# A Mamba scan on one core: the order of the gate, the mean square, the copies and GpSimd's operations inside a step

## The chip, the cores and the metric

One core of one Trainium2 chip runs the whole program. The metric is the device time of one execution in microseconds (us), taken as the median of several runs. The engines named below are TensorE (PE; its weight loads are PEld), VectorE (DVE), ScalarE (ACT), GpSimd (POOL) and SyncE (SP), which here only issues DMA.

## What is computed

The reference is a chain of four blocks on 16 sequences. The change touches only the first, four Mamba layers over 16 sequences of 64 context tokens and 256 tokens (320 positions, model width 128, inner width 256, 16 states). For one layer and one sequence:

```python
hn  = rmsnorm(h, norm_w)                        # mean of squares over 128 channels
xi, z = split(hn @ ip_w.T, 2)
xi  = silu(causal_conv4(xi) + cb)               # 256 channels
dt, Bm, Cm = split(xi @ xp_w.T, [8, 24])
dt  = softplus(dt @ dtp_w.T + dtp_b)
dA  = exp(dt * A); dBu = dt * Bm * xi           # for each of 16 states
state = dA * state + dBu                        # scan over the positions
y   = sum over states of (state * Cm) + xi * Dp
h   = h + (y * silu(z)) @ op_w.T
```

The rest (a final norm, three attention blocks and two feed-forward blocks) follows after the Mamba part and is the same in both kernels. In the fourth layer only the last 256 positions of y, z and h are needed.

## The kernel before

The function `mamba` runs 64 steps, one for each layer and sequence (STEPS = 4 x 16, n = 16 x layer + sequence). Each step handles both halves of 128 inner channels side by side, so most tiles are 128 x 640 values (2 x 320). Every engine has a program of its own, a loop over n and inside it a loop over the 16 states i. Engines are tied together by semaphores alone, and each engine takes its instructions strictly in the order written. For each state i:

- POOL, `make_dbu` (L550): dbu = dtx x B, into a ring of 4 buffers.
- ACT, `decay` (L382): exp(dt x A) for the next state, two instructions, into one of two PSUM tiles DA.
- DVE, `scan` (L466), then the product with C, `cmul` (L474). For i in BY_POOL = (1, 4, 7, 10) the scan writes to SBUF and POOL makes the product, `multiply` (L558).
- PE, `y_mm` (L242): four matmuls that add the state's product to PY in PSUM.

Beside these, each engine does the stages of other steps at fixed i, from tables written out by hand: `before` (PE), `beside` (ACT), `amid` (DVE). In step n these carry out the preparation of step n + 1 (z, its silu, the logarithm by three `ratio` operations on DVE, softplus on POOL) and of step n + 2 (mean square, norm, convolution `xi_mm`, B, C and dt), and the end of step n - 1 (`gate` L482, `out_mm`, `residual` L488).

Waits that matter here:

- `gate(n-1)` on DVE needs all 16 `y_mm` of step n - 1. It reads PY and sz[(n-1) % 2].
- `dx_mm(n)` on PE, four matmuls that start the sum of step n in PY, needs `gate(n-1)` (semaphore yz). `y_mm(n, 0)` is behind it in PE's queue.
- `copy_z(n+1, h)` on ACT (L359) writes sz[(n+1) % 2], the same buffer, and needs yz >= n, so `gate(n-1)` too; it also needs `z_mm(n+1, h)`. `decay(n, 3)` stands between the two copies in ACT's queue.
- `ms(n+2)` on PE (L187, two matmuls into bank F[0]) needs both copies of z (zraw >= 2(n+2)), since z_mm has used the same banks.
- `scan(n, 4)` writes ring buffer 0 again and needs `y_mm(n, 0)`.
- `norm(n+2)` on ACT needs `ms`, and `normed` on DVE needs `norm`.
- `softplus` on POOL has three parts (L529 lp, L533 dt, L537 dtx); the first needs all three `ratio` operations of step n + 1.

The first lines of the copy and of the mean square, as they stand in both kernels:

```python
def copy_z(n, h):
    after(act, s["yz"], n - 1)
    act.wait_ge(s["z_mm"], n * 2 + (h + 1))
def ms(n):
    pe.wait_ge(s["sq"], n + 1)
    after(pe, s["zraw"], n * 2)
```

Of the kernel before, what the change touches and what calls it, by code (L numbers as in the profile page):

```python
# [42 lines left out]
NQ = len(LOG1P)  # L43
# [9 lines left out]
def mamba(nc, sb, ps, sem, dram, hT, ident, ones_mean, eps, scratch):  # L53
# [4 lines left out]
    STEPS = LAYERS * NB  # L58
# [78 lines left out]
    with nc.Block() as block:  # L137
# [45 lines left out]
        def _(pe):  # L183
# [41 lines left out]
            def z_mm(n, h):  # L225
                pe.wait_ge(s["spread"], n * 4 + 2 * h + 2)
                pe.matmul(F[1 - h][:, used(n):TOK], wi[layer(n) % 2][:, (2 + h) * P:(3 + h) * P],
                          hn[:, TAPS - 1 + used(n):TAPS - 1 + TOK], start=True, stop=True).then_inc(s["z_mm"], 1)
# [28 lines left out]
            def before(n):  # L257

                more, far = n + 1 < STEPS, n + 2 < STEPS
                return {  # L260
                    0: lambda: (z_mm(n + 1, 0) if more else None, z_mm(n + 1, 1) if more else None, dx_mm(n)),
                    3: lambda: ms(n + 2) if far else None,
                    4: lambda: out_mm(n - 1) if n else None,
                    6: lambda: xi_mm(n + 2, 0) if far else None,
                    7: lambda: xi_mm(n + 2, 1) if far else None,
                    9: lambda: (bc_mm(n + 2), dt_mm(n + 2, 0)) if far else None,
                    11: lambda: dt_mm(n + 2, 1) if far else None,
                }

            wdt_mm(0)  # L270
# [23 lines left out]
        def _(act):  # L294
# [70 lines left out]
                    a(sqr[i][:], u[n % 2][:], ACT.Square, bias=shifts[:, i:i + 1]).then_inc(s["sqr"], 1)  # L365

            def lead(n):
                act.wait_ge(s["sqr"], n * NQ + NQ)
                a(sqr[0][:], sqr[0][:], ACT.Identity, bias=shifts[:, NQ:NQ + 1], scale=LOG1P_LEAD).then_inc(s["lead"], 1)

            def decay(n, i):
# [13 lines left out]
            def beside(n):  # L385

                more, far = n + 1 < STEPS, n + 2 < STEPS
                return {
                    0: lambda: square(n + 2) if far else None,
                    1: lambda: copy_z(n + 1, 0) if more else None,  # L390
                    2: lambda: copy_z(n + 1, 1) if more else None,
                    3: lambda: norm(n + 2) if far else None,
                    4: lambda: squares(n + 1, (1,)) if more else None,
                    5: lambda: squares(n + 1, (2,)) if more else None,
                    6: lambda: squares(n + 1, (3,)) if more else None,
                    7: lambda: lead(n + 1) if more else None,
                    8: lambda: silus(n + 2 if far else None, n + 1) if more else None,
                    10: lambda: bc_ev(n + 2) if far else None,
                    11: lambda: spread(n + 2, 0) if far else None,
                    12: lambda: spread(n + 2, 1) if far else None,  # L400
                    13: lambda: decay_of_dt(n + 2) if far else None,
                    14: lambda: squares(n + 2, (0,)) if far else None,
                }

            nc.scalar.preload_act_table_set("natural_log_exp_and_others")
# [18 lines left out]
            for n in range(STEPS):  # L424
                todo = beside(n)
                for i in range(NS):
                    if i + 1 < NS:
                        decay(n, i + 1)
                    elif n + 1 < STEPS:
                        decay(n + 1, 0)  # L430
                    if i in todo:
                        todo[i]()
                    if i == 9 and new_layer(n):
                        layer_vectors(new_layer(n))
                        wdt_ev(new_layer(n))

        @block.vector
        def _(dve):
            v = nc.vector

            def normed(n):
                dve.wait_ge(s["rstd"], n + 1)
                after(dve, s["z_mm"], n * 2)
                v.scalar_tensor_tensor(hn[:, TAPS - 1:], hT[:, n % NB, :], vec[layer(n) % 2][:, V_NORM:V_NORM + 1],  # L444
                                       F[0][:, :TOK],
                                       ALU.mult, ALU.mult).then_inc(s["hn"], 1)

            def log1p(n):
                dve.wait_ge(s["lead"], n + 1)
                after(dve, s["lp"], n)  # L450
                left = sqr[0]
                for i in range(1, NQ):
                    after(dve, s["ratio"], n * (NQ - 1) + i - 1)
                    v.scalar_tensor_tensor(ratio[:], sqr[i][:], LOG1P[i][1], left[:], ALU.add,
                                           ALU.mult).then_inc(s["ratio"], 1)
                    left = ratio

            def scan(n, i):
                dve.wait_ge(s["dA"], n * NS + (i + 1))
                dve.wait_ge(s["dbu"], n * NS + (i + 1))  # L460
                x = DA[i % 2][:, :UNIT + TOK]
                h = x
                if i in BY_POOL:
                    after(dve, s["y_mm"], n * NS + i - RING + 1)
                    h = st[i % RING][:, :UNIT + TOK]
                v.tensor_tensor_scan(h, x, dbu[i % RING][:, :UNIT + TOK], 0.0, ALU.mult, ALU.add).then_inc(s["scan"], 1)  # L466

            def cmul(n, i):
                if all(k in BY_POOL for k in range(i - i % CHUNK, i)):
                    dve.wait_ge(cl[i // CHUNK], 16 * (n + 1))  # L470
                after(dve, s["y_mm"], n * NS + i - RING + 1)
                dve.wait_ge(s["scan"], n * NS + (i + 1))
                t = used(n)
                v.tensor_tensor(STH[i % RING][:, :, t:TOK], DAH[i % 2][:, :, t:TOK],  # L474
                                bcast(Cb[i // CHUNK][:, i % CHUNK, t:], 1, HALF), ALU.mult).then_inc(s["cmul"], 1)

            def gate(n):
                dve.wait_ge(s["y_mm"], n * NS + NS)
                after(dve, s["out_mm"], n)
                dve.wait_ge(s["sz"], n + 1)  # L480
                t = used(n)
                v.tensor_tensor(yz[:, :, t:], PY[:, :, t:TOK], sz[n % 2][:, :, t:], ALU.mult).then_inc(s["yz"], 1)  # L482

            def residual(n):
                dve.wait_ge(s["out_mm"], n + 1)
                t = used(n)
                h = hT[:, n % NB, t:]
                v.tensor_tensor(h, h, F[1][:, t:TOK], ALU.add).then_inc(s["res"], 1)  # L488

            def amid(n):  # L490

                more, far = n + 1 < STEPS, n + 2 < STEPS
                return {
                    0: lambda: gate(n - 1) if n else None,
                    5: lambda: normed(n + 2) if far else None,
                    6: lambda: residual(n - 1) if n else None,
                    9: lambda: log1p(n + 1) if more else None,
                }

            for g in range(2):  # L500
                v.memset(DA[g][:, TOK:UNIT], 0.0).then_inc(s["zeros"], 1)
            v.memset(hn[:, 0:TAPS - 1], 0.0).then_inc(s["zeros"], 1)
            for i in range(NQ):
                v.memset(shifts[:, i:i + 1], LOG1P[i][0]).then_inc(s["shifts"], 1)
            v.memset(shifts[:, NQ:NQ + 1], LOG1P_LEAD * LOG1P[0][1]).then_inc(s["shifts"], 1)
            dve.wait_ge(s["zeros"], 3)
            dve.wait_ge(s["wts"], 16 * W_DMAS)
            normed(0)
            log1p(0)
            normed(1)  # L510
            for n in range(STEPS):
                todo = amid(n)
                if n % NB == NB - 2 and layer(n) + 1 < LAYERS:
                    dve.wait_ge(s["wts"], (layer(n) + 2) * 16 * W_DMAS)
                for i in range(NS):
                    scan(n, i)
                    if i in todo:
                        todo[i]()
                    if i not in BY_POOL:
                        cmul(n, i)  # L520
            gate(STEPS - 1)
            residual(STEPS - 1)

        @block.gpsimd
        def _(gp):
# [37 lines left out]
            conv_weights(0)  # L563
            for part in range(3):
                softplus(0, part)
            for n in range(STEPS):
                for i in range(NS):
                    make_dbu(n, i)
                    if i - 2 in BY_POOL:
                        multiply(n, i - 2)  # L570
                    if 11 <= i < 14 and n + 1 < STEPS:
                        softplus(n + 1, i - 11)
                    if i == 7 and new_layer(n):
                        conv_weights(new_layer(n))

# [1141 lines left out]
```

## Time and profile before

| | before |
|---|---|
| median of 3 runs | 4833.95 us (4833.05 to 4834.81) |
| the profiled execution | 4835.54 us, span 4833.8 us |
| mean granted clock of TensorE | 0.951 |
| DVE busy over the span | 3557.1 us, 74% |
| DVE busy, 720 to 1360 us (inside the Mamba part) | 581.12 of 640 us |
| ACT busy there | 438.46 us |
| PE busy there | 529.48 us |
| POOL busy there | 543.85 us |
| mean step, layers 1 to 3 (gates at 111.59 and 2036.83 us, 47 steps) | 40.96 us |
| mean step, layer 4 (gates at 2036.83 and 2614.14 us, 15 steps) | 38.49 us |

The Mamba part takes the first 2650 us or so of the span. Its step is the unit of everything below: a microsecond a step is some 62 us in all. In the timeline the steps repeat closely, so one step read row by row stands for the others. A row's start is when the instruction began to run, and its length covers all the instructions that the view has merged into the row. Consecutive instructions of one engine overlap by about 0.1 us, so the distance between starts is what one costs.

### The profile page before, as it was taken

Reading aid. Unit: us, or ns where it says so; the run is one execution under the profiler, and the core shown is the slowest. Engines: PE = TensorE matmul, PEld = TensorE weight load, DVE = VectorE, ACT = ScalarE, POOL = GpSimd, SP = SyncE. Lnnn points to the kernel's source line nnn. Section 1 sums busy time; section 2 is a strip of 40 time slices with the busy share of each in tenths; the row PEclk is TensorE's granted clock in tenths of the full one; section 3 lists DMA queues with packets and bytes.
Section 4 is the critical chain, followed back from the end, with each engine's and each line's share of the span. In section 5 each row is a group of like instructions: output and inputs, shape, how many; then the busy total and the mean of one; then the engine's idle time right before and its main releaser. Section 6 shows DMA issues by size and latency. Waiting matters only on the chain. (4 is left out here: it accounts for less than half of the span.)

```text
span 4833.8 us, 60981 instructions
## 1 busy us (share of the span) xinstructions
PE 4234.3 (88%) x18792; PEld 2778.4 (57%) x18792; DVE 3557.1 (74%) x4593; ACT 3080.5 (64%) x6924; POOL 2954.8 (61%) x2190
## 2 busy tenths in 40 slices
PE   6888888888888888877776999999999999999998
PEld 3455445554455555555554666777766467777664
DVE  4999999999999999999998565555556355555563
ACT  5666666666666666677775556666655366666553
POOL 4888888888888888888887233444423044444230
PEclk8999999999999999999998999999999999999999
DMA  4333333333343333333332000000000000000000
GB/s 145 134 131 127 130 127 137 129 132 132 127 139 131 132 127 127 131 143 136 133 138 92 18 0 16 1 1 1 1 7 0 18 16 1 1 1 1 7 0 18
DMA packets 88520, 361.81 MB, mean 75 GB/s; under 512 B 11424, under 2 KB 18496, under 8 KB 88224
## 3 DMA queue, kind: packets, MB, share of 16 engines
q1 hardware_dynamic: 88224, 358.23, 20.8%
q8 instruction: 141, 2.31, 0.2%
q14 instruction: 155, 1.27, 0.1%
HBM read 353.47 MB, written 4.72 MB: 74 GB/s over the span
## 5 line engine op out<-in xcount | busy, mean ns | idle before, releaser
L242 PE MATMUL banks<-st,ident 128*128 128x320 f32 (+1 forms) x4096 | 1333.9, 462 | 485.1 <-POOL st L558 268.1
L550 POOL TENSOR_TENSOR dbu<-dtx,Bb 128x640 f32<-128x640 f32 x1024 | 1555.0, 1548 | 0.2
L242 PEld LDWEIGHTS banks<-st,ident 128*128 128x128 f32 x4096 | 785.7, 202 | 976.2 <-DVE st L474 379.6
L382 ACT ACTIVATE banks<-dt,aneg 128x320 f32<-128x320 f32 x2048 | 1000.4, 521 | 524.2 <-DVE st L474 512.1
L466 DVE TENSOR_TENSOR_SCAN banks<-banks,dbu 128x641 f32<-128x641 f32 x768 | 1143.4, 1489 | 146.0 <-POOL dbu L550 86.2
L1260 POOL TENSOR_TENSOR pb_s<-pb_s,rc_s 128x512 f32<-128x512 f32 x512 | 521.3, 1039 | 703.1 <-DVE rc_s L1222 703.1
L474 DVE TENSOR_TENSOR st<-banks,Cb 128x640 f32<-128x640 f32 (+1 forms) x768 | 606.4, 790 | 57.8 <-DVE banks L466 0.5
L1217 DVE TENSOR_REDUCE nmx_s<-banks 128x2 f32<-128x512 f32 x512 | 317.8, 682 | 348.7 <-PE banks L1049 348.7
L1174 ACT ACTIVATE pb_s<-banks,nmx_s 128x256 f32<-128x256 f32 x1024 | 469.4, 484 | 112.7 <-DVE nmx_s L1217 112.7
L558 POOL TENSOR_TENSOR st<-st,Cb 128x640 f32<-128x640 f32 (+1 forms) x256 | 376.3, 1470 | 226.4 <-DVE st L466 225.0
L1228 DVE COPY pT_s<-banks 128x512 f32<-128x512 f32 x512 | 341.3, 676 | 183.7 <-PE banks L1063 183.5
L938 POOL TENSOR_TENSOR pb_x<-pb_x,rc_x 128x1024 f32<-128x1024 f32 x96 | 182.5, 1901 | 373.6 <-DVE rc_x L885 373.6
L466 DVE TENSOR_TENSOR_SCAN st<-banks,dbu 128x641 f32<-128x641 f32 x256 | 379.7, 1483 | 0.0
L202 PE MATMUL banks<-hn,wconv 128*128 128x320 f32 x1024 | 301.8, 438 | 3.5 <-DVE hn L444 3.5
L1025 PE MATMUL banks<-hn_s,weights 128*128 128x256 f32 x1024 | 258.7, 396 | 4.4 <-ACT hn_s L1151 4.4
L1049 PE MATMUL banks<-QK_s 64*128 64x256 f32 x2048 | 257.1, 391 | 0.0
L1063 PE MATMUL banks<-ident,pb_s 128*128 128x128 f32 x2048 | 247.1, 273 | 3.1 <-ACT pb_s L1174 2.3
L1077 PE MATMUL banks<-pT_s,V_s 128*64 128x256 f32 x2048 | 249.3, 385 | 0.0
L202 PEld LDWEIGHTS banks<-hn,wconv 128*128 128x128 f32 x1024 | 196.8, 192 | 86.2 <-DVE hn L444 5.3
L1063 PEld LDWEIGHTS banks<-ident,pb_s 128*128 128x128 f32 x2048 | 231.2, 141 | 19.4 <-issue 4.3
L1049 PEld LDWEIGHTS banks<-QK_s 64*128 64x128 f32 x2048 | 188.2, 187 | 68.3 <-issue 48.6
L1025 PEld LDWEIGHTS banks<-hn_s,weights 128*128 128x128 f32 x1024 | 186.1, 192 | 67.9 <-issue 47.2
(147 smaller groups left out, 6367.3 us busy)
## 6 DMA issues: line engine op xcount, KB each, us to landing
Bb<-scratch SPq DMA_DIRECT2D x256, 640.0 KB, 3.8
Cb<-scratch SPq DMA_DIRECT2D x256, 640.0 KB, 3.8
scratch<-bcf SPq DMA_DIRECT2D x64, 40.0 KB, 3.4
hT<-in_xT SPq DMA_DIRECT2D x1, 2048.0 KB, 9.0
cwb<-in_cw SPq DMA_DIRECT2D x8, 256.0 KB
out_xT<-hT SPq DMA_DIRECT2D x8, 256.0 KB, 2.1
wi<-in_wi SPq DMA_DIRECT2D x4, 256.0 KB
weights<-in_L_qT SPq DMA_DIRECT2D x1, 512.0 KB, 4.0
```

The lines of the kernel that those rows point to most:

```text
L202: mm = pe.matmul(F[h][:, :TOK], wconv[layer(n) % 2][:, k, h * P:(h + 1) * P], hn[:, k:k + TOK], start=(k == 0), stop=(k == TAPS - 1))
L242: mm = pe.matmul(PY[:, h, used(n):TOK], ident[:], STH[i % RING][:, h, used(n):TOK], start=False, stop=(i == NS - 1))
L382: e = a(DAH[i % 2][:, h, :TOK], dt[n % 2][:, h, :], ACT.Exp, scale=aneg[layer(n) % 2][:, h, i:i + 1])
L466: v.tensor_tensor_scan(h, x, dbu[i % RING][:, :UNIT + TOK], 0.0, ALU.mult, ALU.add).then_inc(s["scan"], 1)
L474: v.tensor_tensor(STH[i % RING][:, :, t:TOK], DAH[i % 2][:, :, t:TOK], bcast(Cb[i // CHUNK][:, i % CHUNK, t:], 1, HALF), ALU.mult).then_in ...
L550: gp.tensor_tensor(DBUH[i % RING][:, :, :TOK], dtx[n % 2][:], bcast(Bb[i // CHUNK][:, i % CHUNK, :], 1, HALF), ALU.mult).then_inc(s["dbu"], 1)
L558: gp.tensor_tensor(h, h, bcast(Cb[i // CHUNK][:, i % CHUNK, t:], 1, HALF), ALU.mult).then_inc(s["pmul"], 1)
L1025: mm = pe.matmul(W[i][:, k * SEQ:(k + 1) * SEQ], w[x][:, p * P:(p + 1) * P], hn[n % 2][:], start=True, stop=True)
L1049: mm = pe.matmul(S[2 * i + e][:, t * SEQ:(t + 1) * SEQ], qk[at, 0, t * P:(t + 1) * P], qk[at, 1, :], start=True, stop=True)
L1063: mm = pe.transpose(S[h][:, k * SEQ + t * P:k * SEQ + (t + 1) * P], pb[g % 2][h][:, t, k * P:(k + 1) * P], ident[:])
L1174: a(pb[g % 2][h][:, t, :], S[h][:, t * SEQ:(t + 1) * SEQ], ACT.Exp, bias=nmx[g % 2][h][:, t:t + 1], accum_out=sm[g % 2][h][:, t:t + 1]).th ...
L1260: gp.tensor_tensor(x, x, bcast(rc[g % 2][h][:], 2, SEQ), ALU.mult).then_inc(s["pn"], 1)
```

## The change

Nothing is computed differently; instructions are put in another order within their own engine's queue.

```diff
@@ PE, before(n)
-                    0: lambda: (z_mm(n + 1, 0) if more else None, z_mm(n + 1, 1) if more else None, dx_mm(n)),
-                    3: lambda: ms(n + 2) if far else None,
+                    0: lambda: (z_mm(n + 1, 0) if more else None, z_mm(n + 1, 1) if more else None,
+                                ms(n + 2) if far else None, dx_mm(n)),
                     4: lambda: out_mm(n - 1) if n else None,
                     6: lambda: xi_mm(n + 2, 0) if far else None,
                     7: lambda: xi_mm(n + 2, 1) if far else None,
-                    9: lambda: (bc_mm(n + 2), dt_mm(n + 2, 0)) if far else None,
-                    11: lambda: dt_mm(n + 2, 1) if far else None,
+                    9: lambda: (bc_mm(n + 2), dt_mm(n + 2, 0), dt_mm(n + 2, 1)) if far else None,
@@ ACT
             def lead(n):
-                act.wait_ge(s["sqr"], n * NQ + NQ)
+                act.wait_ge(s["sqr"], n * NQ + 1)
@@ ACT, beside(n)
-                    3: lambda: norm(n + 2) if far else None,
-                    4: lambda: squares(n + 1, (1,)) if more else None,
+                    3: lambda: squares(n + 1, (1,)) if more else None,
+                    4: lambda: norm(n + 2) if far else None,
...
-                    10: lambda: bc_ev(n + 2) if far else None,
-                    11: lambda: spread(n + 2, 0) if far else None,
-                    12: lambda: spread(n + 2, 1) if far else None,
-                    13: lambda: decay_of_dt(n + 2) if far else None,
-                    14: lambda: squares(n + 2, (0,)) if far else None,
+                    9: lambda: bc_ev(n + 2) if far else None,
+                    10: lambda: spread(n + 2, 0) if far else None,
+                    11: lambda: spread(n + 2, 1) if far else None,
+                    12: lambda: decay_of_dt(n + 2) if far else None,
+                    13: lambda: squares(n + 2, (0,)) if far else None,
@@ ACT, loop (at i == 9 the vectors of a new layer now come ahead of the table's entry)
-                    if i in todo:
-                        todo[i]()
                     if i == 9 and new_layer(n):
                         layer_vectors(new_layer(n))
                         wdt_ev(new_layer(n))
+                    if i in todo:
+                        todo[i]()
@@ DVE, amid(n)
-                    0: lambda: gate(n - 1) if n else None,
+                    2: lambda: gate(n - 1) if n else None,
@@ POOL
+                    3: lambda: multiply(n, 1),
+                    6: lambda: multiply(n, 4),
+                    9: lambda: multiply(n, 7),
+                    13: lambda: (softplus(n + 1, 0) if more else None, multiply(n, 10),
+                                 softplus(n + 1, 1) if more else None),
+                    14: lambda: softplus(n + 1, 2) if more else None,
...
                     make_dbu(n, i)
-                    if i - 2 in BY_POOL:
-                        multiply(n, i - 2)
-                    if 11 <= i < 14 and n + 1 < STEPS:
-                        softplus(n + 1, i - 11)
+                    if i in todo:
+                        todo[i]()
```

POOL's order near the end of a step was dbu 11, softplus 0, dbu 12, multiply 10, softplus 1, dbu 13, softplus 2, dbu 14, dbu 15. It becomes dbu 11, dbu 12, dbu 13, softplus 0, multiply 10, softplus 1, dbu 14, softplus 2, dbu 15.

## Rows read from the trace of the kernel before

**Rows 1.** The page's part 1, and from part 5 the group of POOL's dbu.

```profile
PE 4234.3 (88%) x18792; PEld 2778.4 (57%) x18792; DVE 3557.1 (74%) x4593; ACT 3080.5 (64%) x6924; POOL 2954.8 (61%) x2190
...
L550 POOL TENSOR_TENSOR dbu<-dtx,Bb 128x640 f32<-128x640 f32 x1024 | 1555.0, 1548 | 0.2
```

**Rows 2.** Waits, 200 to 2100 us: who waited for whom, us, times, longest.

```profile
POOL lp L529 <- DVE ratio L454: 113.9, 47, 2.5
...
DVE banks L466 <- POOL dbu L550: 56.9, 74, 1.0
...
DVE banks L466 <- ACT banks L382: 38.7, 65, 1.1
```

**Rows 3.** Timeline of DVE, one step: start, us, line, count [idle before <- releaser].

```profile
519.79 1.49 DVE L466 TENSOR_TENSOR_SCAN banks<-banks,dbu 128x641 f32<-128x641 f32 x1
...
522.79 1.48 DVE L466 TENSOR_TENSOR_SCAN st<-banks,dbu 128x641 f32<-128x641 f32 x1
524.19 1.48 DVE L466 TENSOR_TENSOR_SCAN banks<-banks,dbu 128x641 f32<-128x641 f32 x1
...
526.51 1.49 DVE L466 TENSOR_TENSOR_SCAN banks<-banks,dbu 128x641 f32<-128x641 f32 x1
...
528.84 1.48 DVE L466 TENSOR_TENSOR_SCAN st<-banks,dbu 128x641 f32<-128x641 f32 x1
530.93 1.50 DVE L466 TENSOR_TENSOR_SCAN banks<-banks,dbu 128x641 f32<-128x641 f32 x1 [0.60 <-ACT banks L382]
...
541.17 1.71 DVE L454 SCALAR_TENSOR_TENSOR ratio<-sqr 128x640 f32<-128x640 f32 x1
542.92 1.69 DVE L454 SCALAR_TENSOR_TENSOR ratio<-sqr,ratio 128x640 f32<-128x640 f32 x2
...
545.25 1.49 DVE L466 TENSOR_TENSOR_SCAN st<-banks,dbu 128x641 f32<-128x641 f32 x1
...
552.30 1.50 DVE L466 TENSOR_TENSOR_SCAN banks<-banks,dbu 128x641 f32<-128x641 f32 x1 [0.88 <-POOL dbu L550]
...
555.31 1.50 DVE L466 TENSOR_TENSOR_SCAN banks<-banks,dbu 128x641 f32<-128x641 f32 x1 [0.57 <-POOL dbu L550]
...
562.67 0.82 DVE L482 TENSOR_TENSOR yz<-banks,sz 128x640 f32<-128x640 f32 x1 [1.19 <-PE banks L242]
```

**Rows 4.** Timeline of DVE: the gates that bound the layers.

```profile
111.59 0.82 DVE L482 TENSOR_TENSOR yz<-banks,sz 128x640 f32<-128x640 f32 x1
...
2036.83 0.82 DVE L482 TENSOR_TENSOR yz<-banks,sz 128x640 f32<-128x640 f32 x1 [1.01 <-PE banks L242]
...
2614.14 0.67 DVE L482 TENSOR_TENSOR yz<-banks,sz 128x512 f32<-128x512 f32 x1
```

**Rows 5.** Timeline of all engines, 300 to 346 us.

```profile
304.65 2.50 PE L242 MATMUL banks<-st,ident 128*128 128x320 f32 x4 [2.52 <-POOL st L558]
...
317.77 1.34 PE L235 MATMUL banks<-xi,diag 128*128 128x320 f32 x4
...
319.40 0.42 ACT L359 ACTIVATE sz<-banks 128x320 f32<-128x320 f32 x1
...
319.88 0.98 ACT L382 ACTIVATE banks<-dt,aneg 128x320 f32<-128x320 f32 x2
...
321.58 2.42 PE L242 MATMUL banks<-st,ident 128*128 128x320 f32 x8 [1.38 <-POOL st L558]
```

**Rows 6.** Timeline of DVE and POOL, 250 to 268 us: a step with a new layer's weights.

```profile
254.24 1.31 DVE L454 SCALAR_TENSOR_TENSOR ratio<-sqr 128x640 f32<-128x640 f32 x1
255.59 2.90 DVE L454 SCALAR_TENSOR_TENSOR ratio<-sqr,ratio 128x640 f32<-128x640 f32 x2
...
253.31 3.63 POOL L550 TENSOR_TENSOR dbu<-dtx,Bb 128x640 f32<-128x640 f32 x2
```

**Rows 7.** Timeline of layer 4, 2268 to 2307 us: PE's D products there.

```profile
2268.05 1.13 PE L235 MATMUL banks<-xi,diag 128*128 128x256 f32 x4
```

**Rows 8.** Windows: us, busy of PE, PEld, DVE, ACT, POOL, granted clock, DMA.

```profile
304.00:308.00 4.00, 3.35 (x7) 2.27 (x8) 2.99 (x4) 0.98 (x2) 4.00 (x4) 0.57 0.48 164
```

More of the change, by code:

```diff
@@ L565, in _, with beside @@
                 softplus(0, part)
+            def beside(n):
+                more = n + 1 < STEPS
+                return {
+                    3: lambda: multiply(n, 1),
[4 more added lines that the diff above has]
+                    14: lambda: softplus(n + 1, 2) if more else None,
+                }
             for n in range(STEPS):
+                todo = beside(n)
                 for i in range(NS):
                     make_dbu(n, i)
-                    if i - 2 in BY_POOL:
-                        multiply(n, i - 2)
-                    if 11 <= i < 14 and n + 1 < STEPS:
-                        softplus(n + 1, i - 11)
+                    if i in todo:
+                        todo[i]()
                     if i == 7 and new_layer(n):
```

## The prediction

> **What bounds the kernel now.** I read the page's parts 1 and 2 first: PE is 88% busy over the whole span, DVE 74% [rows 1]. That share mixes stages. In the Mamba part, the only one that the change touches, DVE is the busiest, so I turned to DVE's timeline of one step and its waits. There DVE is in front of everything: scan follows scan, and it stops in only four places. In the step from 519.79 us, scan 5 waits for ACT's decay, scans 13 and 14 for POOL's dbu, and the next gate, at 562.67, for PE's last y_mm [rows 3]. The waits view says that this is the pattern: between 200 and 2100 us (46 steps) scans waited 56.9 us for POOL and 38.7 us for ACT, 139 waits, three a step and 2.06 us a step [rows 2]. POOL's own lateness has a source: it waits 2.5 us in each step for DVE's three ratio operations before it may start softplus [rows 2]. A wait costs DVE a little more than its idle time, as the overlap of neighbours is lost too: scan 5 starts 2.09 us after scan 4, where 1.40 (scan 1 to scan 2) is the distance without a wait, so 0.69 is lost. A scan with its product takes 2.32 (scan 2 to 3); scan 13 to 14 takes 3.01, which loses 0.68, and scan 13 itself loses 1.00 by the same reckoning (its 0.88 idle and the overlap) [rows 3]. A step in which the gate doesn't wait takes 40.20 us, a step with the wait 41.35. The mean over 47 steps is (2036.83 - 111.59) / 47 = 40.96, and (2614.14 - 2036.83) / 15 = 38.49 in layer 4 [rows 4]. So the gate's wait costs 0.76 a step on average. The most that this change could win is 0.69 + 1.00 + 0.68 + 0.76 = 3.13 us a step, 7.6% of it.
>
> **What each part removes.** With `norm` behind decay 5, that decay no longer waits for the mean square: -0.69. The gate behind scan 2 comes 3.6 us later, and PE's last y_mm, even when slow, is done by then: -0.76. POOL makes dbu 12 and 13 while it used to wait for the ratios, then softplus 0, multiply 10, softplus 1 and dbu 14: five operations of 1.5 us [rows 1] of which dbu 14 ends some 2 us before scan 14 wants it: -1.68. bc_ev, spread and the rest moved one place earlier on ACT run in gaps; the first needs bc_mm, and ACT then waits for product 9 anyway. dt_mm(1) moved to i = 9 stands ahead of y_mm 9, which nobody wants for four states. lead's shorter wait, the squares moved to i = 3 and the new layer's vectors (three steps) cost nothing: their cover is ACT's waits for products, and uncovered they would cost under 0.4 a step (half a copy of 0.42 [rows 5]) either way. SP's loads wait for dbu and products of the same states as before, and are wanted a step later: nothing.
>
> **What the POOL order adds.** The ratio operations read two SBUF tiles each, as does POOL's dbu. In the usual step the first ratio meets POOL's dbu 11 and takes 1.71, and the other two, with POOL idle, 1.69 together [rows 3]. In the steps with a new layer's weights POOL is 2.4 us late and still has a dbu to make behind the first ratio: then the two dbu take 3.63 instead of 3.05, and the last two ratios 2.90 [rows 6]. So one dbu more in between costs DVE 2.90 - 1.69 = 1.21, and the two engines take turns. In the new order dbu 12 and dbu 13 are both ready, at that very place in every step. I charge two turns: +2.44, bounds 1.2 (one turn) and 3.0 (two whole dbu of 1.5). The Trainium skill, "SBUF — State Buffer", section "SBUF: two separate sides", states that DVE operations with two SBUF inputs and GpSimd operations hold a shared port pair exclusively for a whole instruction; the trace agrees (1.21 for one dbu), and by its rule each turn would be the whole of the other's operation. This eats most of what the dbu waits gave back.
>
> **What the gate's new place adds.** Offsets from scan 0, clock of PE full. Scan 1 at 2.33, scan 2 at 3.73, gate 5.13 to 5.95 (0.82 [rows 4]). Now `copy_z(n+1, 0)` waits for that gate, as it overwrites the z that the gate reads; before, it started at 319.40 while the gate had released PE at 317.77 [rows 5], and didn't wait for it. Decay 3 is queued behind it. Copy from 6.0 (0.42), decay 3 from 6.4 to 7.4 (0.98), second copy to 7.75 [rows 5]. Scan 3 starts at 7.4, not 6.6. PE: ms needs both copies, so it starts at 7.8, and dx_mm and y_mm 0, which scan 4 needs, are behind it. That is 10 matmuls; 8 take 2.42 [rows 5], 10 some 2.9. They end at 10.65, and scan 4 starts at 10.7. In the profile scan 4 is at 528.84 - 519.79 = 9.05 [rows 3]. So +1.65. Behind scan 4 the step is as before: y_mm 1 to 3, out_mm and xi_mm are all wanted late enough, and the longer ratios cover silu.
>
> Sum with the clock full: 1.65 - 0.69 - 0.76 - 1.68 + 2.44 = +0.96 a step, 41.92.
>
> **The clock.** In that new chain PE sits idle from z_mm's end (y_mm 15 and z_mm, eight matmuls of 2.42 together from 0.1, so 2.6) to 7.8, over 5 us. In the trace an idle time of half that is followed by a fall: after 2.52 idle, y_mm 10 takes 2.50 for its four matmuls instead of 1.34 [rows 5], and the granted clock there is 0.57 on average, the engine being at 1.2 GHz for most of it [rows 8]. Of 45 such waits in layers 1 to 3, 37 are followed by four matmuls at the lower level and the other 8 by a partly slow group. Today this costs little, for nobody wants y_mm 10 soon. In the new order the slow matmuls are just those that scan 4 waits for. At the lower level a matmul costs 0.29 more ((2.50 - 1.34) / 4). All ten slow: +2.7 (0.27 each in a row); only about five, as in a short fall: +1.4. I take +2.0, near the middle, as some steps meet two falls in a row and some one: 43.9 a step. In layer 4 products have 256 columns and the D products take 1.13 instead of 1.34 [rows 5, 7]; the same chain gives 38.49 + 1.2 with the clock full (there scan 5 waits less today) and some 1.5 for the clock: 41.2.
>
> Total: 47 x (43.9 - 40.96) = +138; 15 x (41.2 - 38.49) = +41; +179 on the profiled execution of 4835.5, which stands 1.6 above the median, so 4833.95 + 179 = **5013 us**.
>
> **Rivals.**
> 1. The chain, but the clock holds or is back by 7.8 us: 47 x 0.96 + 15 x 1.2 = +63, so 4897 us. For it: ms alone is short, and not every idle time ends in a full fall (8 of 45). Against: 37 of 45.
> 2. The chain and the clock as forecast, but POOL gets in between the ratios once only: 62 x 1.21 = 75 less, 4938 us. For it: only single turns are shown. Against: dbu 13 is queued behind dbu 12 just as dbu 11 was behind dbu 10 there [rows 6].
> 3. All ten matmuls slow in every step, in layer 4 too: 62 x 0.7 = +43, 5056 us.
> 4. The other side: faster. The mechanism is POOL's order: if dbu 12 and 13 don't hold up the ratios (DVE keeps the port through its three operations), 62 x 2.44 = 151 falls away, and with the clock holding the result is 4897 - 151 = 4746 us. It decides when the ratio stretch stays at 3.4 us and the gate chain costs under 2.2 a step. Rows 6 speak against it.
> 5. That the order makes no difference, copies finding the gate done: excluded by the semaphore, as the copy needs yz >= n and the gate is behind scan 2.
>
> **How the numbers follow.** Forecast 0.52; rival 1 0.18; rival 2 0.12; rival 3 0.11; rival 4 and a mix near no change 0.07. The range takes in rivals 1, 2 and 3 with the lower bound of the clock's cost: 4890 to 5060. A measurement of this kernel can tell 0.2% (10 us) from no change; slower by more 0.93, within 0.02, faster 0.05.
>
> **What would show it.** Right: in DVE's timeline no idle time before scans 5, 13 and 14 nor the gate; an idle time before scan 3 (released by ACT, about 0.8) and before scan 4 (released by PE's y_mm, 1 to 3.5); ratios that take about 5.8 us together; copy_z waiting for DVE's gate in ACT's rows and ms for ACT's copy in PE's; the four matmuls of dx_mm at 2.1 instead of 1.1 to 1.3. Wrong: three ratios in 3.4 us (then rival 4), ms, dx_mm and y_mm 0 in 2.9 us together (rival 1), or a new wait at scan 10 or 11, if xi_mm's delay reached silu and the decays behind it, which would add to the time.

## The result and the profile after

The changed kernel takes 5042.15 us (median of 4 runs, 5038.14 to 5044.92) against 4833.53 us for the kernel before (4 runs): a ratio of 1.0431, 95% interval 1.0419 to 1.0443, slower by 208.6 us. The forecast was 5013 us, range 4890 to 5060. The profiled execution took 5044.92 us, its span 5043.1. The engines run the same number of instructions, and the lost time is inside the Mamba part, as the steps below show.

The page after, part 1, and its group of POOL's dbu (they answer to [rows 1]):

```profile
PE 4227.0 (84%) x18792; PEld 2801.2 (56%) x18792; DVE 3694.1 (73%) x4593; ACT 3083.8 (61%) x6924; POOL 3029.9 (60%) x2190
...
L549 POOL TENSOR_TENSOR dbu<-dtx,Bb 128x640 f32<-128x640 f32 x1024 | 1624.7, 1618 | 0.1
```

DVE is busy 137 us longer with the same 4593 instructions, and POOL's dbu takes 1618 ns on average, not 1548. Both go with the two engines holding each other up at the ratio operations, which the rows below show.

Timeline of DVE after, the gates that bound the layers (they answer to [rows 4]):

```profile
116.67 0.81 DVE L481 TENSOR_TENSOR yz<-banks,sz 128x640 f32<-128x640 f32 x1
...
2202.54 0.81 DVE L481 TENSOR_TENSOR yz<-banks,sz 128x640 f32<-128x640 f32 x1
...
2827.22 0.67 DVE L481 TENSOR_TENSOR yz<-banks,sz 128x512 f32<-128x512 f32 x1
```

A step is (2202.54 - 116.67) / 47 = 44.38 us in layers 1 to 3, where it was 40.96, and (2827.22 - 2202.54) / 15 = 41.65 in layer 4, where it was 38.49. That is 47 x 3.42 + 15 x 3.16 = 208 us; the first gate is 5 us later and what follows the last of these gates some 4 us shorter, and the span grew by 209.3.

Waits of DVE after, 200 to 2100 us (who waited for whom, us in total, times, longest us; they answer to [rows 2]), then those of ACT and PE that are new:

```profile
DVE st L465 <- PE banks L242: 140.9, 43, 3.5
DVE banks L465 <- ACT banks L381: 31.2, 49, 0.6
DVE banks L465 <- POOL dbu L549: 1.9, 3, 0.7
```

```profile
ACT sz L358 <- DVE yz L481: 108.4, 43, 2.5
```

```profile
PE banks L187 <- ACT sz L358: 218.1, 43, 5.2
```

POOL's waits have gone (56.9 to 1.9 us), as has the gate's. In their place stands one chain, once in each of the 43 steps of this stretch: the copy of z waits for the gate, the mean square for the copy, and scan 4 for PE. One step of DVE's timeline after (it answers to [rows 3]):

```profile
822.03 1.49 DVE L465 TENSOR_TENSOR_SCAN banks<-banks,dbu 128x641 f32<-128x641 f32 x1
...
825.79 1.47 DVE L465 TENSOR_TENSOR_SCAN banks<-banks,dbu 128x641 f32<-128x641 f32 x1
827.18 0.81 DVE L481 TENSOR_TENSOR yz<-banks,sz 128x640 f32<-128x640 f32 x1
...
829.36 1.50 DVE L465 TENSOR_TENSOR_SCAN banks<-banks,dbu 128x641 f32<-128x641 f32 x1 [0.65 <-ACT banks L381]
...
835.18 1.50 DVE L465 TENSOR_TENSOR_SCAN st<-banks,dbu 128x641 f32<-128x641 f32 x1 [3.39 <-PE banks L242]
836.59 1.48 DVE L465 TENSOR_TENSOR_SCAN banks<-banks,dbu 128x641 f32<-128x641 f32 x1
...
846.80 1.70 DVE L453 SCALAR_TENSOR_TENSOR ratio<-sqr 128x640 f32<-128x640 f32 x1
848.54 4.12 DVE L453 SCALAR_TENSOR_TENSOR ratio<-sqr,ratio 128x640 f32<-128x640 f32 x2
852.58 0.81 DVE L473 TENSOR_TENSOR st<-banks,Cb 128x640 f32<-128x640 f32 x1
853.32 1.48 DVE L465 TENSOR_TENSOR_SCAN st<-banks,dbu 128x641 f32<-128x641 f32 x1
...
859.39 1.49 DVE L465 TENSOR_TENSOR_SCAN banks<-banks,dbu 128x641 f32<-128x641 f32 x1
861.73 1.49 DVE L465 TENSOR_TENSOR_SCAN banks<-banks,dbu 128x641 f32<-128x641 f32 x1
```

Scan 5 follows scan 4 by 1.41 (2.09 before), scan 14 follows scan 13 by 2.34 (3.01 before): those gains are there. Scan 4 stands 835.18 - 822.03 = 13.15 behind scan 0, where it was 9.05. The last two ratios take 4.12 together, where they took 1.69. The rows of the other engines in the same stretch, then the window over the start of PE's part (us, busy of PE, PEld, DVE, ACT, POOL, granted clock, DMA):

```profile
828.01 0.44 ACT L358 ACTIVATE sz<-banks 128x320 f32<-128x320 f32 x1 [2.52 <-DVE yz L481]
828.35 0.97 ACT L381 ACTIVATE banks<-dt,aneg 128x320 f32<-128x320 f32 x2
829.25 0.43 ACT L358 ACTIVATE sz<-banks 128x320 f32<-128x320 f32 x1
...
829.82 1.41 PE L187 MATMUL banks<-sq,ones_mean 128*128 128x320 f32 x2 [5.23 <-ACT sz L358]
...
831.02 2.34 PE L235 MATMUL banks<-xi,diag 128*128 128x320 f32 x4
...
833.16 5.12 PE L242 MATMUL banks<-st,ident 128*128 128x320 f32 x16
...
844.78 7.20 POOL L549 TENSOR_TENSOR dbu<-dtx,Bb 128x640 f32<-128x640 f32 x4
```

```profile
828.00:832.00 4.00, 2.18 (x4) 1.52 (x5) 3.04 (x3) 3.46 (x8) 4.00 (x3) 0.50 0.48 100
```

PE sits idle for 5.23 us; the mean square then starts at 7.8 us of the step, and the granted clock is 0.50, TensorE's lower level of 1.2 GHz. The ten matmuls up to y_mm 0 run from 829.82 to 835.04 (the fourth of the merged row ends there), 5.2 us: the first eight starts are followed by the next 0.53 us or more later, where it is 0.27 at the upper level.

### The profile page after: what moved, and what is told of

It is laid out like the page before. It is cut to its first block and busy times, and to the rows that moved or that the text cites. A ratio compares the mean times of both kernels' runs of the same rounds, so it can differ in the third digit from the quotient of the medians.

```text
span 5043.1 us, 60981 instructions
## 1 busy us (share of the span) xinstructions
PE 4227.0 (84%) x18792; PEld 2801.2 (56%) x18792; DVE 3694.1 (73%) x4593; ACT 3083.8 (61%) x6924; POOL 3029.9 (60%) x2190
## 5 line engine op out<-in xcount | busy, mean ns | idle before, releaser
L549 POOL TENSOR_TENSOR dbu<-dtx,Bb 128x640 f32<-128x640 f32 x1024 | 1624.7, 1618 | 0.1
L242 PE MATMUL banks<-st,ident 128*128 128x320 f32 (+1 forms) x4096 | 1274.2, 453 | 383.6 <-DVE st L473 274.8
L242 PEld LDWEIGHTS banks<-st,ident 128*128 128x128 f32 x4096 | 810.2, 205 | 830.4 <-DVE st L473 426.2
L187 PE MATMUL banks<-sq,ones_mean 128*128 128x320 f32 x128 | 88.8, 796 | 316.4 <-ACT sz L358 310.8
L453 DVE SCALAR_TENSOR_TENSOR ratio<-sqr,ratio 128x640 f32<-128x640 f32 x128 | 259.1, 2024 | 4.4
```

What stands on the lines that cost most here:

```text
L242: mm = pe.matmul(PY[:, h, used(n):TOK], ident[:], STH[i % RING][:, h, used(n):TOK], start=False, stop=(i == NS - 1))
L549: gp.tensor_tensor(DBUH[i % RING][:, :, :TOK], dtx[n % 2][:], bcast(Bb[i // CHUNK][:, i % CHUNK, :], 1, HALF), ALU.mult).then_inc(s["dbu"], 1)
```

## The experiments

Each run is compared with the kernel before on the same chip. The steps quoted are means between gates in layers 1 to 3.

**1. The gate back behind scan 0.**

```diff
-                    2: lambda: gate(n - 1) if n else None,
+                    0: lambda: gate(n - 1) if n else None,
```

> The changed kernel with the gate put back behind scan 0, all else as changed. Theory (the chain gate, copy of z, decay 3, second copy, mean square, D products, y_mm 0 holds scans 3 and 4): copy of z finds the gate done, no wait before scan 3; the mean square starts at about 5.9 us of the step and y_mm 0 ends at 8.8 to 10.5 by the clock, so scan 4 waits 0 to 1.5 in place of 3.4, and the gate waits 0 to 1.2 again: a step of 41 to 42.5, total 4860 to 4920 us. Rival (POOL's new order is the main cost): some 5000 us or more, as only the gate's place is undone.

Measured: 4869.61 us, ratio 1.008 (1.0063 to 1.0097); a step of 41.00.

```profile
DVE yz L481 <- PE banks L242: 30.6, 45, 0.7
DVE banks L465 <- POOL dbu L549: 2.0, 3, 0.7
DVE st L465 <- PE banks L242: 0.9, 1, 0.9
```

The waits of DVE in the same stretch: the gate waits 0.7 again, nothing waits before scan 3, and scan 4 waits once in 46 steps, where it had waited in each one. The single edit takes back 172 of the 209 us. POOL's order was left changed, so it isn't the main cost.

**2. The mean square back behind y_mm 2, the gate left behind scan 2.**

```diff
-                                ms(n + 2) if far else None, dx_mm(n)),
+                                dx_mm(n)),
+                    3: lambda: ms(n + 2) if far else None,
```

> The changed kernel with the mean square back at i = 3 on PE, behind the D products and y_mm 0 to 2; the gate stays behind scan 2. Theory: the copies still wait for the gate and scan 3 still loses 0.74, but y_mm 0 has only eight matmuls behind the gate, from 6.0 to 8.4 us at full clock against 9.7 for scan 4, so scan 4 waits 0 to 1 in place of 3.4: a step of 40.9 to 41.7, total 4835 to 4880 us. Rival (the gate's place is the cost whatever the mean square does): 4980 us or more. Both: ratios stay at 5.8 us together.

Measured: 4877.88 us, ratio 1.0086 (1.007 to 1.0103); a step of 41.23. The waits of DVE:

```profile
DVE banks L466 <- ACT banks L382: 29.8, 46, 0.7
...
DVE st L466 <- ACT banks L382: 3.1, 3, 1.0
```

The 0.65 before scan 3 is still there in each step; of the 3.4 before scan 4, waits of 4.7 us in 7 steps are left. So in the changed kernel the late gate doesn't make the loss by itself: it takes the mean square in front of the D products to turn the copies' wait into scan 4's.

**3. POOL's order back.** In the changed kernel:

```diff
-            def beside(n):
...
-                    if i in todo:
-                        todo[i]()
+                    if i - 2 in BY_POOL:
+                        multiply(n, i - 2)
+                    if 11 <= i < 14 and n + 1 < STEPS:
+                        softplus(n + 1, i - 11)
```

> The changed kernel with POOL's order as before. Theory: the last two ratio operations are back at 1.7 us together in place of 4.1 (-2.44), and scans 13 and 14 wait for dbu again (+1.68); the chain to scan 4 is untouched. A step of 43.2 to 43.7 in layers 1 to 3 in place of 44.4, total 4980 to 5010 us. Rival (POOL's order is the main cost): under 4900 us. Rival (the two cancel): 5042 us.

Measured: 4994.87 us, ratio 1.0333 (1.0316 to 1.0351); a step of 43.66. The last two ratios of a step, durations min/median/max in ns, here and then in the changed kernel:

```profile
L453 DVE SCALAR_TENSOR_TENSOR ratio<-sqr,ratio x128: 824/825/2045, 48.7 to 2757.4; 128x640 f32<-128x640 f32 x128
```

```profile
L453 DVE SCALAR_TENSOR_TENSOR ratio<-sqr,ratio x128: 824/2042/2054, 51.2 to 2807.2; 128x640 f32<-128x640 f32 x128
```

Each of the two costs 2.04 us when a dbu is queued on POOL and 0.83 when none is: 1.22 a turn, two turns a step. POOL's waits of 0.90 and 0.56 at scans 13 and 14 are back. In this kernel the new order is a net loss of 47 us.

**4. PE kept busy while it would wait.**

```diff
+                for _ in range(8 * h if n else 0):
+                    pe.matmul(F[0][:, used(n):TOK], wi[layer(n) % 2][:, (2 + h) * P:(3 + h) * P],
+                              hn[:, TAPS - 1 + used(n):TAPS - 1 + TOK], start=True, stop=True)
                 pe.matmul(F[1 - h][:, used(n):TOK], wi[layer(n) % 2][:, (2 + h) * P:(3 + h) * P],
```

> The changed kernel with z_mm(n+1, 1) done nine times over on PE, only the last of them signalling: the same values, PE busy from 2.6 to about 6.9 us of the step, where it sat idle. Theory (some 2.4 us of the wait before scan 4 is PE's lower clock after that idle time): ms, dx_mm and y_mm 0 run at the upper clock, 2.9 us in place of 5.3, the wait before scan 4 falls from 3.4 to about 1.0, a step of 42 and a total of 4900 to 4930 us. Rival (the clock is no cause, the wait is all queueing): the same 5042 us or more, as PE has more work.

Measured: 4913.1 us, ratio 1.0166 (1.0149 to 1.0183); a step of 42.26, 129 us faster than the changed kernel although PE does more. Timeline of PE and of scans 0 and 4, and the window over PE's part of it:

```profile
826.96 1.49 DVE L468 TENSOR_TENSOR_SCAN banks<-banks,dbu 128x641 f32<-128x641 f32 x1
...
828.82 4.47 PE L228 MATMUL banks<-hn,wi 128*128 128x320 f32 x16
...
834.75 0.78 PE L187 MATMUL banks<-sq,ones_mean 128*128 128x320 f32 x2 [0.92 <-ACT sz L361]
...
835.37 1.24 PE L238 MATMUL banks<-xi,diag 128*128 128x320 f32 x4
...
837.82 1.50 DVE L468 TENSOR_TENSOR_SCAN st<-banks,dbu 128x641 f32<-128x641 f32 x1 [1.10 <-ACT banks L384]
```

```profile
832.00:836.00 4.00, 3.08 (x12) 1.90 (x11) 3.25 (x5) 3.05 (x7) 4.00 (x4) 1.00 0.47 164
```

PE did 16 more matmuls a step (each of the eight calls is two in the trace), the granted clock stayed at 1.00 (2.4 GHz) at the place where it had been 0.50, the mean square took 0.78 in place of 1.41 and the D products 1.24 in place of 2.34. The wait before scan 4 fell from 3.39 to 1.10. (The view puts it down to ACT, but decay 4 was done 2.3 us before; what ended 0.13 us before the scan, as in the changed kernel, is y_mm 0.) Scan 4 stands 10.86 us behind scan 0, where it stood 13.15. So 2.1 to 2.3 us a step, some 60% of the loss, is the price of matmuls at the lower level after PE has sat idle, on a path where somebody waits for them.

**5. The gate alone, in the kernel before.**

```diff
-                    0: lambda: gate(n - 1) if n else None,
+                    2: lambda: gate(n - 1) if n else None,
```

> The kernel before with one edit: the gate behind scan 2. Theory: the gate no longer waits (-0.76 a step), scan 3 waits for the copy of z and decay 3 behind the gate (+0.75), the D products and y_mm 0 begin at 6.0 us of the step and are in time at full clock, up to 0.7 late at the lower one; the mean square waits for the second copy and comes later, and with it norm, decay 5 and scan 5. A step of 40.9 to 41.6: total 4835 to 4870 us. Rival (moving the gate alone gives the 200 us): over 4950 us.

Measured: 4988.13 us, ratio 1.0318 (1.03 to 1.0335); a step of 43.27. The expectation missed by 118 us, and the rival's number was the nearer. One step of its timeline:

```profile
857.37 0.70 PE L187 MATMUL banks<-sq,ones_mean 128*128 128x320 f32 x2
...
858.10 0.53 ACT L319 ACTIVATE lnv<-banks,eps 128x320 f32<-128x320 f32 x1 [4.33 <-PE banks L187]
...
860.04 1.50 DVE L466 TENSOR_TENSOR_SCAN banks<-banks,dbu 128x641 f32<-128x641 f32 x1 [3.08 <-ACT banks L382]
```

The copies come late, so does the mean square (it is behind y_mm 0 to 2, in part at the lower level), and norm stands ahead of decay 5 in ACT's queue: ACT waits 4.33 us with decay 5 behind it, and scan 5 waits 3.08.

**6. The same with norm behind decay 5.**

```diff
-                    3: lambda: norm(n + 2) if far else None,
-                    4: lambda: squares(n + 1, (1,)) if more else None,
+                    3: lambda: squares(n + 1, (1,)) if more else None,
+                    4: lambda: norm(n + 2) if far else None,
```

> The kernel before with two edits: the gate behind scan 2 and norm one place later on ACT, behind decay 5 (the gate alone had cost 153 us, with 3 us before scan 5). Theory: in the run with the gate alone the mean square came late behind the copies, and norm, which stood ahead of decay 5 in ACT's queue, held decay 5 and scan 5; behind decay 5 it holds only normed, which has 2.6 us more. So the wait before scan 5 goes and the step is 41 to 41.6: 4835 to 4875 us. Rival (PE's slow matmuls behind the gate make the loss): 4950 us or more.

Measured: 4887.52 us, ratio 1.0101 (1.0084 to 1.0118); a step of 41.80. 101 of the 153 us are gone, and so is the wait before scan 5. The total is 12 us over the expected range. A wait that I hadn't reckoned with stands in the rows: `normed`, the next thing that norm feeds, now waits itself (44.5 us in 44 steps, between 200 and 2100 us), where I had given it 2.6 us of room. Scan 4 waits too, 23.0 us in 42 steps. No run tells the two apart.

**7. POOL's new order alone, in the kernel before.**

```diff
+                    3: lambda: multiply(n, 1),
+                    6: lambda: multiply(n, 4),
+                    9: lambda: multiply(n, 7),
+                    13: lambda: (softplus(n + 1, 0) if more else None, multiply(n, 10),
+                                 softplus(n + 1, 1) if more else None),
+                    14: lambda: softplus(n + 1, 2) if more else None,
...
-                    if i - 2 in BY_POOL:
-                        multiply(n, i - 2)
-                    if 11 <= i < 14 and n + 1 < STEPS:
-                        softplus(n + 1, i - 11)
+                    if i in todo:
+                        todo[i]()
```

> The kernel before with one edit: POOL's new order. Theory: two turns at the ratio operations (+2.44 a step) against the dbu waits at scans 13 and 14 (-1.68), so +0.76 a step in layers 1 to 3 and +0.5 in layer 4; total 4860 to 4885 us. Rival (POOL's order pays, as the waits for dbu were what bound DVE): 4750 us. The last two ratios together take 4.1 us by the theory, 1.7 by the rival.

Measured: 4925.68 us, ratio 1.0193 (1.0176 to 1.021); a step of 42.57. The last two ratios take 2.04 each, as expected, but the total is 41 us over the range:

```profile
655.16 0.53 ACT L348 ACTIVATE ab<-banks,vec 128x320 f32<-128x320 f32 x1 [3.07 <-PE banks L221]
...
657.01 1.50 DVE L466 TENSOR_TENSOR_SCAN banks<-banks,dbu 128x641 f32<-128x641 f32 x1 [1.23 <-ACT banks L382]
```

Scan 14 no longer waits for dbu 14 but for ACT's decay, which is queued behind spread 1 (ACT's abs and relu of dt's second half), which waits 3.07 for dt_mm 1; that one stands behind y_mm 10 on PE, and so behind POOL's multiply 10. In the kernel before, this second wait ends at about the same time as POOL's: in layers 1 to 3, dbu 14 ends 0.10 us before scan 14 starts, or at most 0.6, and decay 14 in most steps 0.06 to 0.45 before it. Its waits view can't tell them apart.

**8. dt_mm 1 at i = 9, bc_ev to the first square one place earlier, alone in the kernel before.**

```diff
-                    9: lambda: (bc_mm(n + 2), dt_mm(n + 2, 0)) if far else None,
-                    11: lambda: dt_mm(n + 2, 1) if far else None,
+                    9: lambda: (bc_mm(n + 2), dt_mm(n + 2, 0), dt_mm(n + 2, 1)) if far else None,
...
-                    10: lambda: bc_ev(n + 2) if far else None,
-                    11: lambda: spread(n + 2, 0) if far else None,
-                    12: lambda: spread(n + 2, 1) if far else None,
...
+                    9: lambda: bc_ev(n + 2) if far else None,
+                    10: lambda: spread(n + 2, 0) if far else None,
+                    11: lambda: spread(n + 2, 1) if far else None,
...
```

> The kernel before with one edit: dt_mm 1 at i = 9 on PE and bc_ev, spread, u and the first square one place earlier on ACT. Theory: scans 13 and 14 wait for POOL's dbu all the same, so nothing is won, within 10 us of 4834. Rival (the late spread is what makes scan 14 wait in the kernel before): 0.6 a step less, 4800 us.

Measured: 4838.71 us, ratio 1.0008 (0.9999 to 1.0017): no difference. The dbu waits are all there (63.4 us in 89 waits between 200 and 2100 us, where they were 56.9 in 74), though decay 14 is now done over 2 us before scan 14: the second wait is gone, and nothing shows of it.

**9. The mean square ahead of the D products, alone in the kernel before.**

```diff
-                    0: lambda: (z_mm(n + 1, 0) if more else None, z_mm(n + 1, 1) if more else None, dx_mm(n)),
-                    3: lambda: ms(n + 2) if far else None,
+                    0: lambda: (z_mm(n + 1, 0) if more else None, z_mm(n + 1, 1) if more else None,
+                                ms(n + 2) if far else None, dx_mm(n)),
```

> The kernel before with one edit: the mean square ahead of the D products on PE. Theory: the gate stays behind scan 0 and the copies don't wait; the mean square starts at 5.9 us of the step, y_mm 0 ends at 8.8 (full clock) to 10.5, scan 4 (9.05) waits 0 to 1.5; norm gets its input earlier, so scan 5 no longer waits (-0.69). A step of 40.4 to 41.7: total 4810 to 4865 us. Rival (the mean square's place alone makes the loss): over 4950 us.

Measured: 4858.89 us, ratio 1.0048 (1.0032 to 1.0065); a step of 41.18. Scan 5 waits no more, and scan 4 waits 57.0 us for PE in 41 of the 46 steps, 1.4 each, and in the others 9.7 us, put down to POOL. With the gate in its old place the same order costs 24 us.

**10. A third buffer for z in the changed kernel.**

```diff
-    sz = [sb(f"sz{q}", [P, HALF, TOK], F32) for q in range(2)]
+    sz = [sb(f"sz{q}", [P, HALF, TOK], F32) for q in range(3)]
...
             def copy_z(n, h):
-                after(act, s["yz"], n - 1)
+                after(act, s["yz"], n - 2)
```

(and n % 3 wherever sz is used)

> The changed kernel with a third buffer for z, so that the copies of z don't wait for the gate behind scan 2; every order is as changed. Theory (the copies behind the gate are the root of the chain): no wait before scan 3 (-0.74 a step), the mean square runs at about 5.4 us, before the gate is over, and only the D products and y_mm 0 stand behind the gate: y_mm 0 ends at 8.4 us at the upper clock, 9.5 to 10.6 at the lower, against 8.9 for scan 4. A step of 40.2 to 41.7: total 4800 to 4880 us. Rival (the gate's lateness holds scan 4 by itself through the D products, the copies are a side matter): 4950 us or more.

Measured: 4838.26 us, ratio 1.0006 (0.9997 to 1.0016): with every order as changed, the kernel is as fast as before. The waits of DVE:

```profile
DVE st L465 <- ACT banks L381: 25.1, 23, 1.1
DVE st L465 <- PE banks L242: 6.5, 7, 1.0
...
DVE st L465 <- POOL dbu L549: 1.0, 1, 1.0
```

Nothing waits before scan 3, and scan 4 waits about 1.1 in 31 of 46 steps. (Most of these waits are put down to ACT, but decay 4 was done over 2 us before and y_mm 0 ended 0.13 us before the scan, as in run 4.) With the gate this late, the copy's wait for it is the root of the chain: taking it away gives 204 us back.

**11. Each gain without its cost.** The kernel before, with the gate behind scan 1, norm behind decay 5, and on POOL:

```diff
+                    3: lambda: multiply(n, 1),
+                    6: lambda: multiply(n, 4),
+                    9: lambda: multiply(n, 7),
+                    11: lambda: softplus(n + 1, 0) if more else None,
+                    13: lambda: multiply(n, 10),
+                    14: lambda: softplus(n + 1, 1) if more else None,
+                    15: lambda: softplus(n + 1, 2) if more else None,
...
```

> The kernel before with three edits that keep each gain and leave out each cost: gate behind scan 1 (the copies' turn on ACT comes only after it, and y_mm 15 is done by then), norm behind decay 5, and on POOL softplus 0 behind dbu 11 as before, then dbu 12, dbu 13, multiply 10, dbu 14, softplus 1, dbu 15, softplus 2, so that no dbu meets the last two ratios and none comes late. Theory: no gate wait (-0.76), scan 5 (-0.69), scans 13 and 14 (-1.68) of 40.96: 37.8 a step, 35.6 in layer 4, if nothing new is late: 4645 us; up to 4720 if silu and the decays behind it come late for scan 10 or PE's clock makes scan 4 wait. Rival (something else bounds the step near 41, such as ACT or PE): 4800 us or more.

Measured: 4841.5 us, ratio 1.0016 (1.0006 to 1.0026): the rival's result. A step of 40.97:

```profile
835.00 2.50 PE L242 MATMUL banks<-st,ident 128*128 128x320 f32 x4 [4.02 <-POOL st L558]
...
837.29 1.76 PE L221 MATMUL banks<-xi,wdt 128*128 128x320 f32 x4
...
839.09 0.53 ACT L348 ACTIVATE ab<-banks,vec 128x320 f32<-128x320 f32 x1 [4.78 <-PE banks L221]
...
840.93 1.50 DVE L466 TENSOR_TENSOR_SCAN banks<-banks,dbu 128x641 f32<-128x641 f32 x1 [2.94 <-ACT banks L382]
```

All the old waits are gone and one of 2.94 took their place, the one that run 7 had shown: multiply 10, y_mm 10 (2.50 after 4.02 idle), dt_mm 1, spread 1, decay 14, scan 14.

**12. Run 11 with the change's moves of dt_mm, bc_ev and spread.** As in run 8, and with the change's shorter wait of `lead`.

```diff
-                    9: lambda: (bc_mm(n + 2), dt_mm(n + 2, 0)) if far else None,
-                    11: lambda: dt_mm(n + 2, 1) if far else None,
+                    9: lambda: (bc_mm(n + 2), dt_mm(n + 2, 0), dt_mm(n + 2, 1)) if far else None,
...
-                act.wait_ge(s["sqr"], n * NQ + NQ)
+                act.wait_ge(s["sqr"], n * NQ + 1)
...
```

> The kernel before with the gate behind scan 1, norm behind decay 5, POOL's order softplus 0, dbu 12, dbu 13, multiply 10, dbu 14, softplus 1, dbu 15, softplus 2, and in addition the change's own moves of dt_mm 1 to i = 9 on PE and of bc_ev, spread and the rest by one place on ACT. The run without these moves waited 2.94 a step before scan 14, for decay 14 behind spread 1 behind dt_mm 1 behind y_mm 10 behind POOL's multiply 10. Theory: that wait goes, 41.0 - 3.0 = 38.0 a step and some 36 in layer 4: 4660 us (4640 to 4720). Rival (another wait of like size is hidden behind it): 4780 us or more.

Measured: 4682.98 us (5 runs, 4681.7 to 4686.14), ratio 0.9684 (0.9671 to 0.9698): 3.2% faster than the kernel before and 7.1% faster than the changed one (4682.98 / 5042.15 = 0.929). A step of 38.41. The waits of DVE:

```profile
DVE hn L444 <- ACT banks L321: 10.4, 21, 1.2
DVE banks L466 <- ACT banks L382: 2.8, 3, 1.0
DVE banks L466 <- POOL dbu L550: 2.6, 5, 0.5
```

DVE waits 16 us in 1900 where it waited 128 (95.6 of it before scans [rows 2], 31.7 at the gate). The moves that were worth nothing alone (run 8) are worth 158 us here. The wait of `lead` can't be what did it: in run 11 ACT sat idle before it for 0.03 us in all 64 steps together.

## Why the prediction held, and where its sizes were off

**The gains** came as worked out: the waits at scans 5, 13 and 14 and at the gate are gone. One reason was missing. I costed the moves of dt_mm 1 and spread at nothing and gave the -1.68 to POOL's order alone. Run 7 shows that POOL's order without them leaves 1.23 of waiting at scan 14, and runs 11 and 12 that they can be worth 158 us. The sum was right since both edits are in the change; the attribution wasn't, and for that step the right sum is luck. (The prediction also counts "five operations" from softplus 0 to dbu 14; they are four, and dbu 14 ends some 2.2 us before scan 14.) It is much the same with norm: I gave it -0.69, but runs 5 and 6 show that, with the mean square in its old place, it also keeps the late gate from costing 101 us.

**The ratio operations**: +2.44 forecast; from the first ratio to product 9 it is 852.58 - 846.80 = 5.78 against 544.52 - 541.17 = 3.35 before, +2.43. Two turns, as taken; rival 2 (one turn) falls. The price of a turn is less than the other's whole operation: 1.22 for DVE, where a dbu takes 1.5, and some 0.6 for POOL, where a ratio takes 0.83 (the four dbu of the row at 844.78 take 7.20 us, four in a row elsewhere in the step 6.03). The Trainium skill, "SBUF — State Buffer", section "SBUF: two separate sides", states that the shared port pair is locked for a whole instruction and the other side fully blocks. That the two engines take turns agrees with it; the size of a turn is the measured one.

**The chain** with its start at 7.8 us of the step and 0.65 idle before scan 3 is in the rows as forecast, and run 10 shows its root, run 2 its second link.

**The clock** is the term that was mis-sized: +2.0 was taken for ten matmuls between bounds of 1.4 and 2.7. They took 5.2 us against 2.9 in run 4, so +2.3, and run 4 shows the cause. The chain without the clock was a little short as well: 10.86 in run 4, where 10.7 was forecast. Together that is 13.15 for scan 4 in place of 12.7, and 47 x 0.48 = 23 of the 30 us missing (+209 on the span against +179).

The size rested on a count that the trace of the kernel before doesn't bear out, "Of 45 such waits in layers 1 to 3, 37 are followed by four matmuls at the lower level". In layers 1 to 3 there are 44 waits of over 2 us, each of 2.5. All 44 are followed by a fall, but only 14 times do the four matmuls of y_mm 10 take over 2.4 us; mostly six matmuls run at the lower level (5 to 7 in all but one), often only from the second or third on. In the changed kernel it is eight of the ten in 38 of 45 steps. Rival 3 (all ten in every step, 5056 us) is therefore nearer to the 5042 than the forecast is, and isn't met either. The length of the idle time doesn't explain six or eight by itself: in run 11 it is 4.02 us, and six follow. Why there are more here stays open.

**Layer 4** was taken at 41.2 and is 41.65, 7 us more. The rows fit the same term, as the ten matmuls took 3.9 to 4.8 us there in all steps but the first, but no run separates it. Rival 1 (the clock holds, 4897 us) is what run 4 made of the kernel: 4913.

**Rival 4** (faster through POOL's order) falls with run 7: that order alone is 91 us slower.

The parts don't add up: gate alone +153, POOL alone +91, mean square alone +24, dt moves alone +4 against the kernel before, together 272, more than the 209 of the whole. Norm's move takes away part of the gate's cost (run 6), and dt's part of the cost of POOL's order (runs 7, 11 and 12). Norm's move was not run alone.

## What to carry to other kernels

When an instruction is moved later, look for everything that waits for it on other engines and for what is queued behind those; here a copy into a double buffer waited for the moved reader, and a buffer more would have cured it. Put work that is awaited soon ahead of work that waits for something else: the mean square ahead of the D products cost 24 us while its own input came early (run 9), and 164 once it came late (the changed kernel against run 2). And where waits of several causes end together, as at scan 14, one cause removed shows nothing: change them together and read which wait is left.

## What was not expected of the hardware

Kernels of quite different orders have nearly the same mean step: 40.96 before, 41.00 (run 1), 40.97 (run 10), 40.97 (run 11). In the kernel before and in run 10 most single steps take 40.2 or 41.35, by whether slow matmuls fall on an awaited place. In the kernel before that place is y_mm 15, for which the gate waits. Here are its four matmuls ahead of the gate at 562.67, which waited 1.19, and ahead of the next one, at 603.02, which didn't wait:

```profile
560.13 2.50 PE L242 MATMUL banks<-st,ident 128*128 128x320 f32 x4 [0.99 <-DVE st L474]
...
601.64 1.34 PE L242 MATMUL banks<-st,ident 128*128 128x320 f32 x4 [0.99 <-DVE st L474]
```

In run 10 it is y_mm 0, for which scan 4 waits: the eight matmuls from the D products to its end take 2.42 us in a step of 40.15, and 3.3 to 3.8 in the steps of 41.2 to 41.4. In the changed kernel the steps settle after each disturbance at 44.37 with a wait before scan 4 that stays at 3.39 to 3.41. It looks as if the fall of the clock and the wait that it causes hold each other in step, which would make small gains elsewhere vanish. No run here was made to test that, and it stays open.
